# Cross-attention scores computed a second time, transposed, with head pairs packed on 112 rows

## Chip, cores and metric

The kernel runs on one core of a Trainium2 chip. The metric is the device time of one execution in microseconds (us), the median of several runs. A profiled execution gives the trace.

## What is computed

One transformer layer over 16 batches of 256 tokens, width 256, fp32. Context: 77 rows of width 256 per batch.

```
x = x + attention(layernorm(x), context)       # 16 heads of width 16, softmax over 77 keys, biases on q, k, v, o
probs = softmax(layernorm(x) @ router_w)       # 8 experts, the best 2 of each token, weights not renormalized
x = x + sum over the two experts: weight * (silu(h @ gate_w[e]) * (h @ up_w[e])) @ down_w[e]
```

The kernel works with pairs of fp16 numbers (a high and a low part) where fp32 accuracy is needed, so a product takes three fp16 matmuls: high by high, high by low, low by high. The helper three() issues them.

## The kernel before

It is written engine by engine: TensorE (PE), ScalarE (ACT), VectorE (DVE), GpSimd (POOL) and SyncE (SP, which issues most DMAs) each run their own program, in the written order, and wait on semaphores. It has two halves.

**Attention and routing.** batches() runs a pipeline of rounds, 21 for 16 batches; in a round each of six stages has another batch: n loads and projects keys and values, a normalizes x and projects queries, b does scores and softmax, c projects the output and adds the residual, r normalizes again and routes, z scatters rows to expert_rows in DRAM. A batch has eight units of 128 tokens by four heads. For a unit TensorE computes scores with tokens on partitions: the keys of eight heads lie in a block diagonal, k_diag, which eight DMAs (spread_keys) fill, so one product of three matmuls gives four heads (score). VectorE takes the maximum over the keys (maximum) and subtracts it (shift), ScalarE takes exponentials, TensorE transposes the four heads in fp32 (turn_probs), ScalarE rounds them to fp16 (split_probs), a matmul with a negative identity or VectorE forms the low part (take_high, low_probs), and three fp16 matmuls a head weigh the values (weigh_values). A column of ones beside the values gives the sums, by which normalize divides. The order of other work between units is written out in the dictionaries `extra`, `inner`, `outer`.

Layer norm statistics are a chain of 14 small VectorE steps (statistics), issued one at a time by between(). Routing (route_top, combine_weights, take_slots) is small VectorE work; GpSimd copies, subtracts and scatters rows (make_rows, scatter), four indirect DMAs a batch. The weights of expert 0 are split into fp16 parts in twelve pieces, eight in the last rounds and four after them; then ScalarE issues the load of expert 1.

**Experts.** Each expert takes its rows in tiles of 128; TensorE is almost always busy there. This half is the same in both kernels.

Of the kernel before, what the change touches and what calls it, by code (L numbers as in the profile page):

```python
# [23 lines left out]
HG = 4  # L24
UNITS = NT * H // HG
VW = DK + 1
EPS = 1e-5
# [13 lines left out]
EARLY = 8  # L41
# [6 lines left out]
LOW_ON_ACT = (0, 1, 2, 3, 4, 5, 6)  # L48
ROUTE = 3
STAGES = 6  # L50
SCATTER = 2 * NT * 16
HEADS = P // DK
SPREAD = HEADS * 16
# [32 lines left out]
def build(nc, x, ctx_t, w_q, b_q, w_k, b_k, w_v, b_v, w_o, b_o, router_w, gate_w, up_w, down_w, out):  # L86
    rows_dram = nc.dram_tensor("expert_rows", (E * REGION, RW), F32, kind="Internal").ap()
    x_tiles = x.rearrange("(b t p) d -> b p t d", t=NT, p=P)
    out_tiles = out[0:T, :].rearrange("(b t p) d -> b p t d", t=NT, p=P)

    with ExitStack() as stack:
# [14 lines left out]
        minus16 = sb("minus16", [P, P], F16)  # L106
# [16 lines left out]
        bv = sb("bv", [KS, D])  # L123
        bv32 = sb("bv32", [KS, D])
        bo = sb("bo", [1, D])
        bo_wide = sb("bo_wide", [1, D])
        bo_parts = sb("bo_parts", [DK + DK + 1, D], F16)
        row_ones = sb("row_ones", [DK + DK + 1, P], F16)
# [12 lines left out]
        q_hi = sb("q_hi", [P, 2, KC, S], F16)  # L141
        q_lo = sb("q_lo", [P, 2, KC, S], F16)
        cx = sb("cx", [P, KC, KS])
        cx_hi = sb("cx_hi", [P, KC, KS], F16)
        cx_lo = sb("cx_lo", [P, KC, KS], F16)
        k_full = sb("k_full", [P, KC, KS])
        v_full = sb("v_full", [KS, D])
        k_parts = sb("k_parts", [P, 2, KC, KS], F16)
        k_diag = sb("k_diag", [P, 2, 2, KC, P // DK, KS], F16)
        v_parts = sb("v_parts", [KS, 2, 2, H, VW], F16)  # L150

        row_max = sb("row_max", [P, 2, HG])
        probs = sb("probs", [P, 2, HG, KS])
        pt_hi = sb("pt_hi", [KS, 2, HG * P], F16)
        pt_lo = sb("pt_lo", [KS, 2, HG * P], F16)
        inv_sum = sb("inv_sum", [P, H])
# [5 lines left out]
        x2 = sb("x2", [P, NT, D])  # L162
# [13 lines left out]
        slot_of = sb("slot_of", [P, NT, 2, E])  # L176
        slot_f = sb("slot_f", [P, NT, 2])
# [24 lines left out]
        ps_score = [banks[0], banks[1]]  # L202
        ps_probs = [banks[2], banks[3]]
        ps_att, ps_a, ps_r, ps_c = banks[4:8]
# [36 lines left out]
        v_part = sem("v_part")  # L241
        kd_ready = sem("kd_ready")
        kd_clear = sem("kd_clear")
        s_made = sem("s_made")
        max_ready = sem("max_ready")
        shifted = sem("shifted")
        exp_ready = sem("exp_ready")
        p_turned = sem("p_turned")
        pt_hi_ready = sem("pt_hi_ready")
        p_rest = sem("p_rest")  # L250
        lo_by_act = sem("lo_by_act")
        lo_by_dve = sem("lo_by_dve")
# [7 lines left out]
        bo_ready = sem("bo_ready")  # L260
        x2_ready = sem("x2_ready")
# [8 lines left out]
        route_w = sem("route_w")  # L270
        route_s = sem("route_s")
        ones_set = sem("ones_set")
# [7 lines left out]
        row_hi_ready = sem("row_hi_ready")  # L280
        row_ready = sem("row_ready")
        scattered = sem("scattered")
# [31 lines left out]
        def batches(eng, body):  # L314

            for first in range(STAGES):
                body(*[At(first - stage) if first >= stage else None for stage in range(STAGES)])
            with eng.Fori(0, (B - STAGES) // 2) as k:
                for odd in range(2):
                    body(*[At(STAGES + odd - stage, k, 2) for stage in range(STAGES)])  # L320
            for first in range(B, B + STAGES - 1):
                body(*[At(first - stage) if first - stage < B else None for stage in range(STAGES)])

        def early_pieces(c, r):

            return range(EARLY) if r and not c else ()

        def unit(c, b, a, u):


            at, v = (c, u + UNITS) if u < 0 else (b, u) if u < UNITS else (a, u - UNITS)
            return (at, v) if at else None

        def low_done(eng, i, u):

            back, v = divmod(u, UNITS)
            on_act = v in LOW_ON_ACT
            done = [w for w in range(v + 1) if (w in LOW_ON_ACT) == on_act]
            per = len(LOW_ON_ACT) if on_act else UNITS - len(LOW_ON_ACT)
            after(eng, lo_by_act if on_act else lo_by_dve, i.value(per, per * back + len(done)))  # L340

        def of_act(u):

            return len([w for w in LOW_ON_ACT if w <= u])
# [12 lines left out]
        def _(sp):  # L357
# [6 lines left out]
            sp.dma_start(bv[:], b_v.partition_broadcast(KS)).then_inc(r_in, 16)  # L364
# [5 lines left out]
            def load_a(j):  # L370

                after(sp, xn_ready, j.value(NT))
                sp.dma_start(xin[:], x_tiles[bass.ds(j.value(1), 1)].rearrange("a p t d -> p (a t) d")).then_inc(x_in, 16)

                after(sp, cx_lo_ready, j.value(1))
                sp.dma_start(cx[:], ctx_t[bass.ds(j.value(1), 1)].rearrange("a (c p) k -> p (a c) k", p=P)).then_inc(cx_in, 16)

            def store_c(j):

                after(sp, x2_ready, j.value(1, 1))  # L380
                sp.dma_start(out_tiles[bass.ds(j.value(1), 1)].rearrange("a p t d -> p (a t) d"), x2[:]).then_inc(x2_out, 16)
# [6 lines left out]
            def spread_keys(j):  # L388

                par = j.plus % 2  # L390
                after(sp, k_part, j.value(2, 2))
                apart(sp, passed)
                after(sp, s_made, j.value(UNITS, -UNITS))
                apart(sp, passed)
# [4 lines left out]
            def round_of(j):  # L399
                load_a(j)  # L400
                spread_keys(j - 1)
                store_c(j - 3)
                load_c(j - 2)

            sp.wait_ge(kd_clear, 1)
            load_a(At(1))
            spread_keys(At(0))
            load_a(At(2))
            spread_keys(At(1))
            round_of(At(3))  # L410
            with sp.Fori(0, (B - 4) // 2) as k:
                for odd in range(2):
                    round_of(At(4 + odd, k, 2))
            spread_keys(At(B - 1))
            for j in range(B - 3, B):
                store_c(At(j))
                if j + 1 < B:
                    load_c(At(j + 1))
# [8 lines left out]
            sp.wait_ge(const_ready, 9)  # L427
            pad_expert(0)

            sp.wait_ge(scattered, SCATTER * B)  # L430
# [31 lines left out]
        def _(pe):  # L462
# [8 lines left out]
            def turn_x(j):  # L471

                after(pe, xn_ready, j.value(NT, NT))
                after(pe, kv_full, j.value(KC + 1, KC + 1))
# [5 lines left out]
            def project_kv(j):  # L480

                after(pe, cx_lo_ready, j.value(1, 1))
                after(pe, q_lo_ready, j.value(KC))
                for m in range(KC):
                    three(ps_a[:, m * KS:(m + 1) * KS],
                          lambda c: w_hi[:, 1, c, m * P:(m + 1) * P], lambda c: w_lo[:, 1, c, m * P:(m + 1) * P],
                          lambda c: cx_hi[:, c, :], lambda c: cx_lo[:, c, :], KC)
                three(ps_a[0:KS, KC * KS:KC * KS + D], lambda c: cx_hi[:, c, :], lambda c: cx_lo[:, c, :],
# [881 lines left out]
```

## Time and profile before

| | |
|---|---|
| median of 3 runs | 968.82 us (967.0 to 968.85) |
| the profiled execution | 968.31 us |
| span in the trace | 966.6 us |
| TensorE, VectorE, ScalarE, GpSimd busy in the span | 865.7, 620.9, 472.9, 249.0 us |
| chain that ended last | 52% TensorE, 5% DMA, 5% VectorE, 3% ScalarE |

Busy time of TensorE counts overlapping, pipelined matmuls, so it says that an engine had work and not that it ran at its peak. The gap in it near 340 to 384 us divides the two halves.

### The profile page before, as it was taken

The numbers are of one execution on the slowest core, as the hardware profiler recorded it, in microseconds if no ns is written. First come the engines' busy times: TensorE is split into PE (matmuls) and PEld (weight loads), VectorE is DVE, ScalarE is ACT, GpSimd is POOL, SyncE is SP. The second block draws the span as 40 slices with busy tenths as digits, with TensorE's granted clock in tenths as the row PEclk, the third lists the DMA queues.
The fourth block names the chain that finished last, engine by engine and source line by source line (L and its number), as shares of the span: only waits on it lengthen the run. The fifth ranks groups of instructions, "written<-read, shape, count | busy, mean of one in ns | idle before, by whom it ended". The sixth has DMA issues, their size and how long they took to land.

```text
span 966.6 us, 32114 instructions
## 1 busy us (share of the span) xinstructions
PE 865.7 (90%) x12208; PEld 776.2 (80%) x12208; DVE 620.9 (64%) x1943; ACT 472.9 (49%) x903; POOL 249.0 (26%) x299
## 2 busy tenths in 40 slices
PE   1899999999999830999999999999999999999995
PEld 1577777777777620989999999899999989999995
DVE  5688888888888753658457447545745747544443
ACT  2578877888788730535335225333433525322321
POOL 3112443444334333112122112112212212211111
PEclk9999999999999955999999999999999999999999
DMA  6012232223221216162523322522432342222221
GB/s 225 24 42 56 71 97 68 77 64 100 67 77 51 89 40 220 24 186 34 163 53 101 89 56 35 164 33 56 130 63 52 96 122 35 33 33 34 33 33 17
DMA packets 69072, 73.57 MB, mean 76 GB/s; under 512 B 19724, under 2 KB 62810, under 8 KB 69018
## 3 DMA queue, kind: packets, MB, share of 16 engines
q1 hardware_dynamic: 44986, 32.98, 11.8%
q0 software_dynamic: 12944, 17.87, 10.6%
q10 hardware_dynamic: 11088, 22.02, 6.6%
q8 instruction: 32, 0.52, 0.2%
q14 instruction: 22, 0.18, 0.1%
HBM read 45.18 MB, written 26.39 MB: 74 GB/s over the span
## 4 chain that ended last, share of the span: by engine, by line
PE 52%; DMA 5%; DVE 5%; ACT 3%; issue 2%; ACTq 1%; POOL 1%; POOLq 0%; DVEq 0%; SPq 0%
PE bank L466 11%; PE bank L468 11%; PE bank L467 11%; PE bank L656 5%; PE bank L658 5%; PE bank L657 5%; DMA raw<-expert_rows 4%; PE bank L631 2%; DVE e_lo L1075 1%; DVE h_full L1194 1%; DMA expert_rows<-rows,slot_u 1%; ACT h_hi L797 1%; ACT g_act L795 1%; ACT pt_hi L722 1%; DVE h_lo L1200 1%
## 5 line engine op out<-in xcount | busy, mean ns | idle before, releaser
L466 PE MATMUL bank<-xg,e_hi 128*128 128x128 f16 x2176 | 373.6, 220 | 0.7 <-DVE xg L1171 0.6
L467 PE MATMUL bank<-xg,e_hi 128*128 128x128 f16 x2176 | 373.6, 220 | 0.0
L468 PE MATMUL bank<-xg,e_lo 128*128 128x128 f16 x2176 | 373.5, 220 | 0.0
L1340 POOL DMA_INDIRECT out<-y_sb,tok_row x68 | 113.5, 1669 | 473.2 <-DVE y_sb L1189 449.7
L466 PEld LDWEIGHTS bank<-xg,e_hi 128*128 128x128 f16 x2176 | 213.7, 98 | 2.0 <-issue 0.8
L467 PEld LDWEIGHTS bank<-xg,e_hi 128*128 128x128 f16 x2176 | 213.7, 98 | 0.8
L468 PEld LDWEIGHTS bank<-xg,e_lo 128*128 128x128 f16 x2176 | 213.7, 98 | 0.0
L795 ACT ACTIVATE g_act<-bank 128x512 f32<-128x512 f32 x136 | 81.2, 597 | 249.9 <-PE bank L468 234.7
L1194 DVE SCALAR_TENSOR_TENSOR h_full<-bank,g_act 128x512 f32<-128x512 f32 x136 | 94.0, 691 | 130.5 <-ACT g_act L795 122.8
L656 PE MATMUL bank<-e_hi,h_hi 128*128 128x256 f16 x544 | 148.3, 273 | 3.7 <-DVE h_lo L1200 3.7
L657 PE MATMUL bank<-e_lo,h_hi 128*128 128x256 f16 x544 | 148.3, 273 | 0.0
L658 PE MATMUL bank<-e_hi,h_lo 128*128 128x256 f16 x544 | 148.3, 273 | 0.0
L797 ACT ACTIVATE h_hi<-h_full 128x512 f16<-128x512 f32 x136 | 85.7, 630 | 103.7 <-DVE h_full L1194 103.7
L1200 DVE TENSOR_TENSOR h_lo<-h_full,h_hi 128x512 f16<-128x512 f32 x136 | 94.1, 692 | 51.4 <-ACT h_hi L797 48.0
L520 PE MATMUL bank<-ident,probs 128*77 128x128 f32 x512 | 83.2, 286 | 0.0
L754 ACT ACTIVATE pt_lo<-bank 77x512 f16<-77x512 f32 x112 | 65.9, 589 | 28.5 <-PE bank L527 28.4
L716 ACT ACTIVATE probs<-probs 128x308 f32<-128x308 f32 x128 | 58.2, 455 | 37.0 <-DVE probs L952 36.7
L722 ACT ACTIVATE pt_hi<-bank 77x512 f16<-77x512 f32 x128 | 74.2, 580 | 1.1 <-PE bank L520 0.7
L1313 POOL DMA_INDIRECT expert_rows<-rows,slot_u x64 | 66.6, 1040 | 29.0 <-issue 24.1
L1171 DVE COPY xg<-bank 128x512 f16<-128x512 f16 x68 | 28.8, 423 | 69.2 <-PE bank L468 53.9
L946 DVE TENSOR_REDUCE row_max<-bank 128x4 f32<-128x308 f32 x128 | 59.7, 467 | 3.3 <-PE bank L468 1.7
L1075 DVE SCALAR_TENSOR_TENSOR e_lo<-e_stage,e_hi 128x512 f16<-128x512 f32 x96 | 61.4, 683 | 0.0
(172 smaller groups left out, 1699.7 us busy)
## 6 DMA issues: line engine op xcount, KB each, us to landing
raw<-expert_rows SPq DMA_DIRECT2D x68, 132.5 KB, 2.5
e_stage<-in_gate_w ACTq DMA_DIRECT2D x7, 1024.0 KB
e_stage<-in_up_w ACTq DMA_DIRECT2D x7, 1024.0 KB
e_stage<-in_down_w ACTq DMA_DIRECT2D x7, 1024.0 KB
expert_rows<-pads SPq DMA_DIRECT2D x8, 530.0 KB, 3.6
xin<-in_x SPq DMA_DIRECT2D x16, 256.0 KB, 2.8
xres<-in_x SPq DMA_DIRECT2D x16, 256.0 KB, 3.1
out<-x SPq DMA_DIRECT2D x16, 256.0 KB
```

The lines of the kernel that those rows point to most:

```text
L466: pe.matmul(dst, a_hi(c), b_hi(c), start=c == 0, stop=False)
L467: pe.matmul(dst, a_hi(c), b_lo(c), start=False, stop=False)
L468: mm = pe.matmul(dst, a_lo(c), b_hi(c), start=False, stop=ends and c == chunks - 1)
L656: pe.matmul(ps_y[:, 0:D], h_hi[:, f, :], e_hi[:, parity, at:at + D], start=f == 0, stop=False)
L657: pe.matmul(ps_y[:, 0:D], h_hi[:, f, :], e_lo[:, parity, at:at + D], start=False, stop=False)
L658: mm = pe.matmul(ps_y[:, 0:D], h_lo[:, f, :], e_hi[:, parity, at:at + D], start=False, stop=f == FC - 1)
L722: act.activation(pt_hi[:, u % 2, :], ps_probs[u % 2][0:KS, :], ACT.Copy).then_inc(pt_hi_ready, 1)
L795: act.activation(g_act[:, s, :], ps_gate[s][:], ACT.Silu, scale=1.0 / WS).then_inc(silu_ready, 1)
L797: act.activation(h_hi[:, s * FS:(s + 1) * FS, :].rearrange("p f t -> p (f t)"), h_full[:, s, :], ACT.Copy).then_inc(h_hi_ready, 1)
L1194: dve.scalar_tensor_tensor(h_full[:, s, :], ps_up[s][:], H_DOWN, g_act[:, s, :], ALU.mult, ALU.mult).then_inc(h_ready, 1)
L1200: dve.tensor_tensor(h_lo[:, s * FS:(s + 1) * FS, :].rearrange("p f t -> p (f t)"), h_full[:, s, :], h_hi[:, s * FS:(s + 1) * FS, :].rearra ...
L1340: pool.indirect_dma_start(out, bass.IndirectOffsetOnAxis(tok_row[:], 0), y_sb[:], None, compute_op=ALU.add).then_inc(added, 16)
```

## The change

Only the attention half changes.

- **Scores twice.** Queries and keys are written to DRAM (q_dram, k_dram) and read back packed: two heads on 32 rows, three such blocks one above the other (high, low, high for queries; high, high, low for keys), 96 rows, so one matmul gives the whole product. The row scores (score, six units of six or four heads) serve for the maxima alone. The maxima are scaled, rounded to fp16, transposed (turn_max), copied (copy_max) and sent by a DMA (pack_max) into 16 more rows of the queries; constant rows of the keys pick the own head's maximum and subtract it. A matmul on 112 rows per head (score_t) then gives transposed, shifted scores of 256 tokens.
- **Weighting.** ScalarE's exponential of these (two heads at once) is used in fp32 as it is, with fp32 values: one matmul per head and 128 tokens.
- **Biases.** The bias of the values is carried through the output projection once, into the bias of the output.
- **Who does what.** Keys' and values' evacuation goes to ScalarE; rounding of rows, combining weights and placing slots go from VectorE to GpSimd, sums of the router's exponentials to ScalarE. Rows are routed and scattered in one stage.
- **Order.** Stages are now p (statistics of x), n (projections of queries and keys, stores, packs), a (row scores, values), b (transposed scores, weighting), c, r. x2 has two buffers. All twelve early pieces of expert 0 are split in rounds 3 to 5, and the load of expert 1 is issued ahead of the last five rounds.

```diff
-            def spread_keys(j):
-                ...
-                for h in range(HEADS):
-                    own = slice(h * DK, (h + 1) * DK)
-                    sp.dma_start(k_diag[own, par, :, :, h, :], k_parts[own]).then_inc(kd_ready, 16)
+            def store_k(j):
+                after(sp, k_sided, j.value(SIDES, SIDES))
+                after(sp, k_packed, j.value(PACKS))
+                sp.dma_start(k_dram, k_sides[:].rearrange("p l m a k -> p l (m a k)")).then_inc(k_stored, 16)
+            def store_q(j, part, ready):
+                after(sp, ready, j.value(KC, KC))
+                after(sp, q_packed, j.value(PACKS))
+                sp.dma_start(q_dram[:, part, :], q_parts[:, part].rearrange("p m s -> p (m s)")).then_inc(q_stored[part], 16)
+            def pack_max(j):
+                after(sp, max_t_ready, j.value(1, 1))
+                after(sp, st_made, j.value(PAIRS, -PAIRS))
+                sp.dma_start(q_pack[PACKED:FULL, j.plus % 2, :, :],
+                             max_t[:].unsqueeze(1).broadcast_to([H, PAIRS, S])).then_inc(max_packed, 16)
+            def pack_q(j):
+                for block, part in ((0, 0), (2, 0), (1, 1)):
+                    after(sp, q_stored[part], j.value(16, 16))
+                    after(sp, st_made, j.value(PAIRS, -PAIRS))
+                    rows = slice(block * BLOCK, (block + 1) * BLOCK)
+                    sp.dma_start(q_pack[rows, j.plus % 2].rearrange("x (q m) s -> x q (m s)", m=KC),
+                                 q_dram[:, part].rearrange("(q x) w -> x q w", q=QUARTERS)).then_inc(q_packed, 16)
...
+            def body(p, n, a, b, c, r):
+                if p and (p.reg is not None or p.plus):
+                    load_x(p)
+                    load_cx(p)
+                if n:
+                    store_k(n)
+                    store_q(n, 0, q_hi_ready)
+                    store_q(n, 1, q_lo_ready)
+                if c:
+                    store_c(c)
+                    ...
+                if a:
+                    pack_max(a)
+                if n:
+                    pack_k(n)
+                    pack_q(n)
...
+            def score(j, u):
+                if u == 0:
+                    after(pe, q_packed, j.value(PACKS, PACKS))
+                    after(pe, k_packed, j.value(PACKS, PACKS))
+                    after(pe, max_t_ready, j.value(1))
+                else:
+                    after(pe, max_ready, j.value(UNITS, u))
+                for pair in range(first, end):
+                    mm = pe.matmul(ps_score[:, at:at + SIDES * KS].rearrange("p (a k) -> p a k", a=SIDES),
+                                   q_pack[0:PACKED, par, pair, t * P:(t + 1) * P], k_pack[0:PACKED, par, pair, :, :],
+                                   start=True, stop=True)
+            def score_t(j, pair):
+                if pair == 0:
+                    after(pe, max_packed, j.value(16, 16))
+                after(pe, exp_ready, j.value(PAIRS, pair - 1))
+                for side in range(SIDES):
+                    mm = pe.matmul(ps_scores_t[pair % 2][0:KS, side * S:(side + 1) * S], k_pack[0:FULL, par, pair, side, :],
+                                   q_pack[0:FULL, par, pair, :], start=True, stop=True)
+            def weigh_values(j, pair):
+                after(pe, exp_ready, j.value(PAIRS, pair + 1))
+                for side, h in enumerate(heads_of(pair)):
+                    for t in range(NT):
+                        mm = pe.matmul(ps_att[t][:, h * VW:(h + 1) * VW],
+                                       probs_t[:, pair, side * S + t * P:side * S + (t + 1) * P],
+                                       v_own[:, par, h, :], start=True, stop=True)
```

The order of a round after the change, by engine (numbers are units or head pairs; weighing 7 belongs to the batch before):

- TensorE: weigh_values 7 (c), project_v (a), score_t 0 (b), project_k (n), score_t 1, turn_att (c), turn_x (n), weigh_values 0, score 0 (a), score_t 2, weigh_values 1, score 1, project_q (n), score_t 3, project_o (c), score 2, weigh_values 2, score_t 4, score 3, turn_x2 (r), weigh_values 3, score 4, score_t 5, router (r), weigh_values 4, score 5, score_t 6, weigh_values 5, ranks (r), turn_max (a), score_t 7, weigh_values 6.
- VectorE: normalize (c) twice, maximum 0 (a), low_att (c), low_x (n), maximum 1, low_q (n), residual (c), maximum 2, sum_x (c), sum_x (p), then maximum 3, 4, route_top (r), maximum 5 and shrink_max with steps of the statistics between them, take_slots (r), invert_sums (r), early pieces.
- ScalarE: norm (n), full_v (a), exponentials 0 (b), full_k (n), exponentials 1, split_att (c), split_x (n), norm (r), exponentials 2, split_q (n), exponentials 3 and 4, copy_x2 (r), exponentials 5 and 6, router_exp (r), copy_max (a), exponentials 7, early pieces.
- GpSimd: split_k (n), make_rows (r), split_cx (p), combine_weights, place and scatter (r).

## Rows read from the trace of the kernel before

**Rows 1.** Windows: start:end, length, busy us of each engine (instructions), granted clock, DMA share, GB/s.
```profile
216.00:240.00 24.00, 22.56 (x299) 17.69 (x299) 21.23 (x86) 19.49 (x41) 11.44 (x18) 1.00 0.31 90
...
336.00:360.00 24.00, 9.53 (x97) 6.28 (x97) 12.34 (x64) 9.88 (x20) 7.29 (x11) 0.56 0.12 41
```
**Rows 2.** Timeline of SP's queue over one round: start, duration, DMA.
```profile
228.19 0.37 SPq L373 DMA_DIRECT2D xin<-in_x  x1
228.74 0.37 SPq L376 DMA_DIRECT2D cx<-in_ctx_t  x1
229.38 5.09 SPq L397 DMA_DIRECT2D k_diag<-k_parts  x8
...
247.46 0.37 SPq L373 DMA_DIRECT2D xin<-in_x  x1
```
**Rows 3.** Groups by line, 50 to 330 us: busy us, mean ns, idle before.
```profile
L520 PE MATMUL bank<-ident,probs 128*77 128x128 f32 x464 | 75.2, 285 | 0.0
...
L952 DVE TENSOR_TENSOR probs<-bank,row_max 128x308 f32<-128x308 f32 x116 | 54.6, 471 | 0.5
...
L520 PEld LDWEIGHTS bank<-ident,probs 128*77 128x77 f32 x464 | 50.7, 148 | 0.0
```
**Rows 4.** Timeline of TensorE's matmuls, where their starts give the pitch.
```profile
304.67 0.17 PE L468 MATMUL bank<-v_parts,pt_lo 77*128 77x17 f16 x1
304.70 0.64 PE L520 MATMUL bank<-ident,probs 128*77 128x128 f32 x4
305.18 0.60 PE L477 MATMUL bank<-ident,xn 128*128 128x128 f32 x4
...
307.64 0.28 PE L466 MATMUL bank<-xt_hi,w_hi 128*128 128x256 f16 x1
...
308.96 0.29 PE L466 MATMUL bank<-k_diag,q_hi 128*128 128x308 f16 x1
```
**Rows 5.** Timeline of VectorE, where consecutive starts give the pitch.
```profile
235.59 0.69 DVE L981 SCALAR_TENSOR_TENSOR x<-bank,xres 128x512 f32<-128x512 f32 x1 [1.36 <-PE bank L563]
236.20 0.47 DVE L952 TENSOR_TENSOR probs<-bank,row_max 128x308 f32<-128x308 f32 x1
236.59 0.74 DVE L856 BATCH_NORM_STATS2 ln_stats<-x 128x6 f32<-128x256 f32 x2
237.25 0.86 DVE L938 SCALAR_TENSOR_TENSOR q_lo<-bank,bq,q_hi 128x256 f16<-128x256 f32 x2
238.02 0.37 DVE L882 BATCH_NORM_AGGREGATE ln_mv<-ln_stats 128x2 f32<-128x6 f32 x4
...
241.09 0.16 DVE L908 SCALAR_TENSOR_TENSOR ln_rstd<-ln_tmp,ln_rstd 128x4 f32<-128x4 f32 x1
241.29 0.16 DVE L902 TENSOR_TENSOR ln_tmp<-ln_rstd 128x4 f32<-128x4 f32 x1
```
**Rows 6.** Timeline of ScalarE in the same round.
```profile
234.72 0.82 ACT L710 ACTIVATE q_hi<-bank,bq 128x256 f16<-128x256 f32 x2
...
237.54 1.01 ACT L733 ACTIVATE x2t<-bank 128x1024 f16<-128x1024 f16 x1
```
**Rows 7.** Timeline of GpSimd in the same round.
```profile
233.62 1.12 POOL L1301 TENSOR_TENSOR rows<-x2n,rows 128x512 f16<-128x512 f32 x1 [4.13 <-DVE rows L933]
...
235.26 0.32 POOL L1273 CAST cx_hi<-cx 128x154 f16<-128x154 f32 x1 [0.33 <-POOL token_i L1302]
...
236.58 1.04 POOL L1313 DMA_INDIRECT expert_rows<-rows,slot_u  x1 [0.44 <-issue]
237.93 0.98 POOL L1313 DMA_INDIRECT expert_rows<-rows,slot_u  x1 [0.30 <-issue]
```
**Rows 8.** DMA issues, 20 to 345 us: count, size, median us to landing.
```profile
cx<-in_ctx_t SPq DMA_DIRECT2D x15, 77.0 KB, 2.5
```
**Rows 9.** The end of the attention half: a piece of the chain, then TensorE's timeline.
```profile
373.64 6.99 DMA expert_rows<-rows,slot_u
...
384.46 0.60 PE L631 MATMUL bank<-ident,raw 128*128 128x128 f16 x4 [19.27 <-DMA raw<-expert_rows]
```

More of the change, by code:

```diff
@@ new lines, in pack_k @@
+            def pack_k(j):
+                after(sp, k_stored, j.value(16, 16))
+                apart(sp, passed)
+                after(sp, st_made, j.value(PAIRS, -PAIRS))
+                for block, part in enumerate((0, 0, 1)):
+                    rows = slice(block * BLOCK, (block + 1) * BLOCK)
+                    sp.dma_start(k_pack[rows, j.plus % 2].rearrange("x (q m) a k -> x q (m a k)", m=KC),
+                                 k_dram[:, part].rearrange("(q x) w -> x q w", q=QUARTERS)).then_inc(k_packed, 16)
@@ L1089, in between, with run @@
                         next(chain, None)
-                def finish(chain):
-                    for _ in chain:
-                        pass
+                def run(stage, *args):
+                    stage(*args)
+                    between()
                 def start(chain):
                     under_way.append(chain)
-                weights_chain = combine_weights(z, z.plus % 2) if z else None
-                slots_chain = take_slots(z, z.plus % 2) if z else None
-                inner = {2: [(a, low_x)],
-                         3: [(n, lambda j: sum_x(j, 0, xin, x_in, 16, x_summed)),
-                             (r, lambda j: high_rows(j, j.plus % 2))],
-                         4: [(c, residual)]}
@@ L1141, in body, with complete @@
-                while under_way:
-                    under_way = [chain for chain in under_way if next(chain, False) is None]
+                def complete():
+                    while under_way:
+                        under_way[:] = [chain for chain in under_way if next(chain, False) is None]
+                if c and c.reg is None and c.plus == 0:
+                    whole_bias()
+                if c:
+                    normalize(c, 0, between)
+                    normalize(c, 1, between)
@@ new lines, in body @@
+                if a:
+                    maximum(a, 0)
+                if c:
+                    low_att(c)
+                if n:
+                    low_x(n)
+                if a:
+                    maximum(a, 1)
+                if n:
+                    low_q(n)
+                if c:
+                    residual(c)
+                if a:
+                    maximum(a, 2)
+                if c:
+                    sum_x(c, 1, x2[:, c.plus % 2], x2_ready, 1, x2_summed)
+                if p:
+                    sum_x(p, 0, xin[:], x_in, 16, x_summed)
@@ new lines, in body @@
+                if m:
+                    start(statistics(m, p, c))
+                    between()
+                if a:
+                    run(maximum, a, 3)
+                between()
+                between()
+                if a:
+                    run(maximum, a, 4)
+                if r:
+                    start(route_top(r))
+                    between()
+                between()
+                between()
+                if a:
+                    run(maximum, a, 5)
+                    run(shrink_max, a)
```

730 lines of the change are left out of this document (386 added, 344 removed).

## Prediction

> **What bounds the kernel now.** I read the windows first. In the attention half a 24 us stretch holds 22.56 us of TensorE, 21.23 of VectorE, 19.49 of ScalarE and 11.44 of GpSimd, at the full granted clock; when the batches run out, TensorE is busy 9.53 of 24 us and the clock averages 0.56 [rows 1]. The expert half after it is the same code on both sides, so only the time to its first matmul, 384.46 us [rows 9], can move. The SP queue then gives the length of a round, one batch through each stage: the load of x is issued at 228.19 and again at 247.46, so 19.27 us [rows 2]. No wait in a round is long: TensorE carries the round and VectorE is close behind.
>
> **What goes.** Per batch TensorE loses 32 fp32 transposes of probabilities, four in 0.48 us [rows 4], 3.8 us; 96 narrow fp16 matmuls at 0.03 us [rows 4], 2.9; and the correction and the threefold scores. VectorE loses eight subtractions of 0.47 us [rows 3] and much routing; ScalarE loses the splitting of probabilities. SP loses eight key DMAs a round (5.09 us of issue [rows 2]) and gets ten stores and packs. These engines were full, so this much would be worth several us a round if nothing else took their place.
>
> **What TensorE gets.** 256 columns cost 0.11 us (twelve matmuls from 307.64 to 308.96 [rows 4]). Transposed scores are 16 of 256 columns, 1.8 us; row scores 16 of 154, by proportion 1.1. Kept projections, transposes and routing are 5.8 us by the same pitches (32 matmuls of 256 columns for q, v and o at 0.11, eight fp32 transposes at 0.12, some 1.3 for the narrow rest). That makes 8.7. The 32 fp32 weighting matmuls have no row: fp32 is seen only in transposes. From below they cost what a narrow fp16 one does, 0.03; from above, a load and a matmul of the fp32 group end to end, 0.148 + 0.285 = 0.43 [rows 3]. The nearest row is the fp32 pitch, 0.12, but that is a transpose; I take 0.2, 6.4 us, a sum of 15.1. Both ends stay: 9.7 to 22.5.
>
> The Trainium skill ("FP8 and Floating Point Precision", TensorE Precision Notes) has a true fp32 matmul make four passes through the array. Four times 0.03 would be 0.12 and a sum of 12.5; four times the fp32 pitch 0.48 and 24. No run so far shows a non-transposing one.
>
> **The new round is a ring.** The maxima of batch a reach q_pack by a DMA, and behind that DMA in SP's queue stand the packs of the next batch, without which its first row score can't start. There is one bank of row scores, so each unit's score also waits for the maximum of the unit before, and VectorE takes its other work between them. I walk it from the first row score, t = 0; VectorE pitches come from [rows 5].
> - Row score to VectorE 0.40. Maxima over 462 elements: 308 elements have a pitch of 0.39, so 0.56. Maximum 0, low_att 0.61, low_x 0.61, maximum 1: 2.74.
> - low_x ends at 2.25; project_q 1.32 and its latency to 3.8 [rows 4]; split_q 0.82 [rows 6]; low_q can't start before 4.7. VectorE stands 2.0 us.
> - low_q 0.77, residual 0.61, maximum 2 0.39, two statistics inputs 1.32, aggregation 0.37: 8.2. Maximum 3 and three dependent steps of 0.20: 9.35. Maximum 4, 9.9; route_top with steps between, 11 small operations at about 0.13: 11.35. Maximum 5, a step and shrink_max: 12.15.
> - Ranks, two small transposes, latency: 12.6. copy_max, like one split_q, half of 0.82 and start-up: 13.1.
> - SP: reaction 0.2. A DMA behind a wait is issued 0.55 after the one before it (228.19 to 228.74 [rows 2]), one without at about its own 0.41; a four-dimensional one takes 5.09 / 8 = 0.64 [rows 2], the dear end. pack_max, three of pack_k, three of pack_q: the last starts 3.2 later, 16.3 (17.6 at 0.64). A landing takes 2.5 us [rows 8]. The next first row score is at 18.8, or 20.1 at the dear end.
>
> SP waits on x2 and on the stored q before it gets here, all past by 9. Queued behind pack_max and the packs are only the next x and context, which have 5 us to spare.
>
> Inside those 18.8, TensorE: score_t 7, weighings 6 and 7, project_v, then score_t 0 at the landing of the maxima, 13.3 + 2.5 = 15.8; project_k, ScalarE's full_k behind an exponential, turn_x at 17.5, weighing 0 to 18.8. The two ways meet, and a weighing dearer than 0.2 decides at once.
>
> **GpSimd has a ring as well.** It now places and weighs the rows after VectorE's take_slots (13.4), then scatters, then splits the next keys, then makes the next rows. A 154-element copy takes 0.32 us, the subtraction of rows 1.12 and one scatter 1.35 with its gap [rows 7]. Two weights and five placing steps at 0.33: 2.4. Four scatters: 5.3. Keys: two splits and two sided copies, with waits 2.6. Rows: index, copy, subtraction, with waits 2.7. So rows stand at 26.4; transposes, copy_x2 (1.01 [rows 6]), router, route_top, ranks and slots add 5.7 with the slack used. The ring is 18.7: just as long. Without waits between its steps it would be 17.5; with 0.3 us at each of ten, 20.5.
>
> **Fill and drain.** The first row score comes near 30 us by my estimate: constants and the first statistics to 16, projections at the start's slow clock to 24, then a store and a pack, each with its landing. Three short rounds of 16, 16.5 and 18.5 reach 81. Eleven full rounds of 18.8 reach 288. The load of expert 1 is now issued there, in the midst of packs and a scatter. Before, it met the last scatter, which landed 6.99 us after its issue [rows 9] against 2.5 otherwise, so I price the meeting at 4.5, moved and not saved: 292.5. One round without a new x, 18, then 10 to batch 12's slots: 320.5. GpSimd's ring without keys sets the last three: 10.4 and 4.3, 14.7 each, 364.6. Placing 2.4, scatters and landing 6.8, raw rows and reaction 3.4: the experts start at 377.2. The twelve early weight pieces lie in the filling rounds, where VectorE and ScalarE wait for packs; uncovered they'd cost 12 x 0.61, the pitch of a 512-element operation [rows 5], 7 us. Against 384.46 that is 7.3 us less, and 968.31 - 7.3 = **961.0 us** (the median shown, 968.82, lies 0.5 above the profiled execution). Of that, 0.47 x 11 = 5 come from the rounds.
>
> **Rivals.** (1) *The rings hold, as summed*: 961, by itself 950 to 969. For it: two rings and TensorE's way agree on 18.8. Chance 0.44.
> (2) *fp32 weighting makes TensorE the bound*. From 0.2 us per matmul on, each 0.1 lengthens the weighings 6, 7 and 0 in the ring by 1.2. At 0.43 the sum of 22.5 sets the round, 3.7 us over 18.8 in 11 rounds: 1002. For it: an fp32 load alone takes 148 ns [rows 3], the pitch of five narrow fp16 matmuls. Against: only 17 columns move. Chance 0.16. The four passes of the Trainium skill's page above are this rival's case, if they come at the fp32 pitch.
> (3) *GpSimd's ring decides*, at 20.5: 1.7 x 11 and three drains of 1.5 more, 961 + 19 + 4.5 = 985 (it decides once its waits pass 0.1 us each more than summed). For it: seven small operations in a chain, each waiting on its own semaphore. Against: scatters already run at an even pitch. Chance 0.14.
> (4) *The rings are shorter*: waits overlap better, the packs' landing hides some of TensorE's way, and the round comes to 17. 1.8 x 11 less: 941. For it: of the 18.8 VectorE works for only some 13 (its pitches above, the two normalizations and the rest of the statistics). Chance 0.16.
> (5) *The change moves the work and not the end*: round 19.3 by SP's issues at the middle of their bounds, 961 + 5.5, within 0.2%: 967. Chance 0.10.
>
> **Numbers.** A measurement of this kernel tells 0.2%, some 1.9 us, from no change. Faster: 0.40 of case 1 and all of case 4, 0.56. Same: 0.02 of case 1 and case 5, 0.12. Slower: 0.02 of case 1 and cases 2 and 3, 0.32. The range reaches from below case 4 to just above case 3, 938 to 990; it leaves out most of case 2's dear end and a little of case 4.
>
> **What would show it.** In the changed profile: x loads 18.8 us apart in the loop; VectorE standing 2 us ahead of low_q; TensorE's score_t 0 waiting for the DMA of the maxima and the first row score for that of the queries; a pitch near 0.2 us in the weighting group; rows made about 7 us after the round's first row score, with GpSimd idle some 5 us a round; the last scatter landing in 2.5 us and a late pack where expert 1 loads. The prediction is wrong if the fp32 matmuls cost over 0.3, if packs land later than 3 us among the scatters, or if TensorE's waits pull its granted clock down as the empty stretch at 336 us shows, where everything on it would double.

## The result and the profile after

The changed kernel takes **1055.46 us** (1053.81 to 1057.1, eight runs) against 968.19 (967.0 to 970.37, eight runs) for the kernel before: ratio **1.0899 [1.0886, 1.0911]**, slower by 87 us. The prediction was 961.0, in a range of 938 to 990: wrong in sign and outside the range. The profiled execution took 1055.47 us with a span of 1053.7.

The windows of the changed kernel answer to [rows 1], with the same columns: TensorE, its weight loads (PEld), VectorE, ScalarE, GpSimd (the number ahead of the last two is the granted clock: 1.00 is 2.4 GHz, 0.50 is 1.2).

```profile
216.00:240.00 24.00, 22.11 (x191) 19.71 (x190) 13.12 (x53) 11.80 (x27) 12.21 (x24) 0.78 0.44 128
...
264.00:288.00 24.00, 22.24 (x174) 20.15 (x174) 11.59 (x49) 10.85 (x25) 10.75 (x21) 0.71 0.32 92
...
384.00:408.00 24.00, 24.00 (x139) 22.53 (x137) 9.56 (x41) 8.03 (x18) 7.34 (x14) 0.50 0.26 74
408.00:432.00 24.00, 23.46 (x138) 21.61 (x137) 7.50 (x39) 8.15 (x19) 7.79 (x17) 0.50 0.17 49
```

VectorE and ScalarE have come down to half of each window, as the change meant; GpSimd, which took over work, stays at some 11 us. TensorE has not come down: it is busy for 22 of 24 us with far fewer instructions (174 against 299), and its clock, 1.00 before, is 0.71 in the loop (0.78 in one window) and 0.50 behind it. In the window at 384 it stays at 0.50 though TensorE is busy for all of the 24 us. SP's queue gives the round, and answers to [rows 2]:

```profile
238.44 0.40 SPq L393 DMA_DIRECT2D xin<-in_x  x1
...
259.01 0.63 SPq L419 DMA_DIRECT2D q_pack<-max_t  x1
259.90 1.33 SPq L429 DMA_DIRECT2D k_pack<-packed_keys  x3
261.35 1.30 SPq L439 DMA_DIRECT2D q_pack<-packed_queries  x3
263.23 0.40 SPq L393 DMA_DIRECT2D xin<-in_x  x1
```

This round is 24.8 us; the ten loads of x from 120.45 to 335.94 are 23.9 apart in the mean, where 18.8 was summed. Inside the round, windows of 1 us:

```profile
261.00:262.00 1.00, 1.00 (x7) 1.00 (x6) 0.00 (x0) 0.00 (x0) 0.51 (x1) 0.50 0.78 155
...
268.00:269.00 1.00, 1.00 (x13) 1.00 (x11) 0.82 (x2) 1.00 (x3) 1.00 (x2) 1.00 0.00 0
269.00:270.00 1.00, 0.38 (x5) 0.18 (x4) 1.00 (x3) 0.22 (x1) 1.00 (x3) 1.00 0.00 0
...
271.00:272.00 1.00, 1.00 (x6) 0.74 (x5) 0.00 (x0) 0.00 (x0) 0.76 (x2) 0.50 0.18 59
...
274.00:275.00 1.00, 1.00 (x12) 0.91 (x11) 0.65 (x2) 0.11 (x1) 0.00 (x0) 1.00 0.37 128
```

The mean of 0.71 is a mean of two levels. From 257 to 266 the level is 0.50, and in the window at 261 VectorE and ScalarE stand still while TensorE is busy throughout. The same matmuls at both levels, which answer to [rows 3, 4] (the second fence is TensorE's timeline; each fp32 matmul is recorded as two instructions, and starts give the pitch):

```profile
L608 PEld LDWEIGHTS bank<-v_own,probs_t 77*128 77x128 f32 x1024 | 181.2, 268 | 0.9
L608 PE MATMUL bank<-v_own,probs_t 77*128 77x17 f32 x1024 | 178.9, 315 | 0.0
```

```profile
258.88 3.44 PE L608 MATMUL bank<-v_own,probs_t 77*128 77x17 f32 x16
262.16 0.41 PE L519 MATMUL bank<-w_hi,cx_hi 128*77 128x256 f16 x1
...
266.97 0.96 PE L608 MATMUL bank<-v_own,probs_t 77*128 77x17 f32 x8
267.78 0.37 PE L574 MATMUL bank<-k_pack,q_pack 96*128 96x154 f16 x3
...
270.07 0.28 PE L519 MATMUL bank<-xt_hi,w_hi 128*128 128x256 f16 x1 [0.70 <-DVE xt_lo L1073]
```

Eight weightings (16 instructions) take 3.28 us from 258.88 to 262.16, 0.41 each, at 1.2 GHz; four take 0.81 from 266.97 to 267.78, 0.20 each, at 2.4. The prediction's 0.2 was right, at a clock that the kernel has for less than half of the round.

The end of the attention half, which answers to [rows 9], in TensorE's timeline:

```profile
369.61 0.56 PE L574 MATMUL bank<-k_pack,q_pack 96*128 96x154 f16 x3 [5.62 <-DMA q_pack<-packed_queries]
...
473.75 0.61 PE L743 MATMUL bank<-ident,raw 128*128 128x128 f16 x4 [12.23 <-DMA raw<-expert_rows]
```

The experts start at 473.75 us, 89.3 later than before (384.46); they then take 580.0 us against 582.1. The whole loss lies ahead of that line.

### The profile page after: what moved, and what is told of

Read it like the earlier page. It is cut to its first block, busy times and chain, and to the rows that moved or that the text cites. A ratio compares the mean times of both kernels' runs of the same rounds, so it can differ in the third digit from the quotient of the medians.

```text
span 1053.7 us, 29795 instructions
## 1 busy us (share of the span) xinstructions
PE 947.9 (90%) x11238; PEld 883.0 (84%) x11238; DVE 539.0 (51%) x1640; ACT 398.8 (38%) x775; POOL 302.5 (29%) x427
## 4 chain that ended last, share of the span: by engine, by line
PE 45%; DMA 4%; DVE 3%; ACT 2%; issue 1%; ACTq 1%; POOL 0%; POOLq 0%; DVEq 0%; SPq 0%
PE bank L519 10%; PE bank L521 10%; PE bank L520 10%; PE bank L768 5%; PE bank L770 5%; PE bank L769 5%; DMA raw<-expert_rows 3%; PE bank L743 1%; DVE h_full L1299 1%; ACT h_hi L943 1%; ACT g_act L941 1%; DVE e_lo L1176 1%; DVE h_lo L1305 1%; ACTq L331 0%; DMA expert_rows<-rows,slot_u 0%
## 5 line engine op out<-in xcount | busy, mean ns | idle before, releaser
L608 PEld LDWEIGHTS bank<-v_own,probs_t 77*128 77x128 f32 x1024 | 181.2, 268 | 0.9
L608 PE MATMUL bank<-v_own,probs_t 77*128 77x17 f32 x1024 | 178.9, 315 | 0.0
L844 ACT ACTIVATE probs_t<-bank 77x512 f32<-77x512 f32 x128 | 75.4, 591 | 106.0 <-PE bank L594 104.8
L1086 DVE TENSOR_REDUCE row_max<-bank 128x6 f32<-128x462 f32 (+1 forms) x96 | 55.3, 577 | 86.6 <-PE bank L574 86.3
L594 PE MATMUL bank<-q_pack,k_pack 112*77 112x256 f16 x256 | 70.6, 374 | 1.6 <-DMA q_pack<-max_t 1.6
L1448 POOL DMA_INDIRECT expert_rows<-rows,slot_u x64 | 63.8, 997 | 28.6 <-issue 17.6
L768 PEld LDWEIGHTS bank<-e_hi,h_hi 128*128 128x128 f16 x544 | 53.2, 98 | 9.9 <-DVE h_lo L1305 5.2
```

The source lines that it names most:

```text
L608: mm = pe.matmul(ps_att[t][:, h * VW:(h + 1) * VW], probs_t[:, pair, side * S + t * P:side * S + (t + 1) * P], v_own[:, par, h, :], start= ...
L768: pe.matmul(ps_y[:, 0:D], h_hi[:, f, :], e_hi[:, parity, at:at + D], start=f == 0, stop=False)
```

## Experiments

Theory at the start: TensorE is the bound because its clock falls. Rivals: the fp32 weighting is too dear by itself; waits for the ring of maxima and packs stretch the round (alone, or by pulling the clock down). Rounds below are means of nine intervals of x loads from about 110 us on, which gives 19.4 for the kernel before and 23.9 after.

**e1, weighting in fp16.**
```diff
-        v_own = sb("v_own", [KS, 2, H, VW])
+        v_own = sb("v_own", [KS, 2, H, VW], F16)
-        probs_t = sb("probs_t", [KS, PAIRS, SIDES * S])
+        probs_t = sb("probs_t", [KS, PAIRS, SIDES * S], F16)
```


> The changed kernel with probabilities and values rounded once to fp16, so the weighting is one fp16 matmul per head and 128 tokens (the low parts are left out). Theory A (the fp32 weighting of 17 columns leaves TensorE at half clock, and at half clock its work sets the round): TensorE then has some 11 us of work at full clock, the granted clock in the batches rises from 0.71 to above 0.9, the round goes from 24.7 us to that of the rings, 18.8 to 19.5, the time to 955 to 975. Theory B (TensorE's waits pull the clock down, not the weighting): TensorE has less to do and waits more, the clock stays at 0.5 to 0.75, round about 21, time about 1000. Theory C (the weighting's work alone is too much, the clock matters little): 6.4 us less of TensorE's work at the same 0.71, round about 19, about 970.

Measured: 1001.13 us, 1.0341 [1.0287, 1.0395], rounds of 20.8. A window of it:

```profile
216.00:240.00 24.00, 17.70 (x150) 13.80 (x149) 11.89 (x49) 11.85 (x28) 11.97 (x22) 0.64 0.41 119
```

With TensorE busy 17.7 of 24 us the clock is hardly better: 0.64 to 0.86 in the windows from 96 to 312 us, 0.75 in the mean. The fp32 weighting is about 54 of the 87 us, but what is left is slower than before, at a low clock still. Clock, rounds and time are what theory B forecast, the one of the waits, and TensorE does wait more here (for maxima up to 1.5 us); by itself e1 can't tell the two apart.

**e2, wider fp32 columns, and e4, fp32 weighting in the kernel before.**
```diff
-VW = DK + 1
+VW = 2 * DK
```


> The changed kernel with 32 instead of 17 columns of values per head (15 of them ones that nobody reads): the same count of matmuls and weight loads, almost twice the moving columns. Theory A, if the columns that move decide the clock: the same work raises the clock above 0.71, the time falls below 1030 though no instruction is saved. Theory A, if the fp32 loads decide it: 1055, clock 0.71. Theories B and C: 1055 to 1060, clock 0.71.

Measured: 1055.87 us, 1.0906 [1.0875, 1.0938], clock 0.71: 32 columns for 17 change nothing, nor do they change the pitch (four weightings in 0.82 us from 267.21 to 268.03).

```diff
-        pt_hi = sb("pt_hi", [KS, 2, HG * P], F16)
+        pt_hi = sb("pt_hi", [KS, 2, HG * P])
...
-                    mm = three(ps_att[:, h * VW:(h + 1) * VW], ...
+                    mm = pe.matmul(ps_att[:, h * VW:(h + 1) * VW], pt_hi[:, u % 2, g * P:(g + 1) * P],
+                                   v_parts[:, par, 0, h, :], start=True, stop=True)
...
```
The steps that formed the low parts of the probabilities (take_high, low_probs) go with it.

> The kernel before with the weighting alone done in fp32 (32 fp32 matmuls of 17 columns a batch, 0.2 us each at full clock, in place of 96 of fp16 at 0.03; the correction matmuls and the low parts of the probabilities go, the values are used in fp32). Nothing waits on DRAM here and TensorE's waits are short. Theory A: the clock in the batches falls clearly below 1.0 here too, and the time rises by more than the work, above 1010. Theory B: clock 1.0; 6.4 - 2.9 - 1.5 = 2 us a round more at most, 16 x 2 = 32, 1000. Theory C: the same 1000.

Measured: 981.62 us, 1.0139 [1.0061, 1.0218], rounds of 20.8, and of 20.1 where the clock is 1.00 throughout (217.44 to 237.54). Two windows and TensorE's timeline:

```profile
120.00:144.00 24.00, 23.91 (x203) 21.10 (x202) 16.60 (x68) 13.24 (x29) 8.36 (x16) 0.86 0.22 64
...
240.00:264.00 24.00, 23.91 (x234) 21.44 (x232) 19.43 (x78) 15.64 (x33) 9.26 (x15) 1.00 0.23 66
```

```profile
216.02 0.96 PE L542 MATMUL bank<-v_parts,pt_hi 77*128 77x17 f32 x8
216.83 0.64 PE L520 MATMUL bank<-ident,probs 128*77 128x128 f32 x4
```

The same 0.20 us a weighting, and the clock is 1.00 in all but two of the windows from 96 to 336 us. In the old order each four weightings are followed by four fp32 transposes of 128 columns, and the scores are threefold. In the other two windows it is 0.86, at the same busy 23.91 us, and the rounds there are 23.3 us. So fp32 weighting with the old rest costs 14 us, within the bound of theories B and C (1000), and theory A in its first form, that this weighting by itself halves the clock, falls.

**e3, useless wide matmuls, and e12, useless narrow ones** between the weightings of the changed kernel (24 and 72 a batch).
```diff
                         mm = pe.matmul(ps_att[t][:, h * VW:(h + 1) * VW],
...
+                        if (side, t) != (SIDES - 1, NT - 1):
+                            pe.matmul(ps_att[t][:, H * VW:512], w_hi[:, 0, 0, 0:P], w_hi[:, 0, 0, 0:512 - H * VW], start=True, stop=True)
```


> The changed kernel with 24 useless fp16 matmuls of 240 columns a batch put between the fp32 weighting matmuls (their sums go to unread columns of the same banks). 2.6 us more work a round at full clock. Theory A: the clock rises towards 1.0 and the round shortens in spite of it, to 20 to 22 us; 990 to 1020. Theory B: the waits are as they were, the clock stays, 24 x 0.2 us more a round: 1055 + 60 = 1115. Theory C: 2.6 to 5 us more a round, 1090 to 1120.

> The changed kernel with useless matmuls in the same 24 places a batch as in the filled kernel, but each 240-column matmul is replaced by three of 16 columns, which at 0.03 us each take about as long. Theory N (the wide columns raise the granted clock, not that gaps are closed or that the rounds are longer): clock stays near 0.71, the 72 narrow matmuls cost 2.2 us a round at 2.4 GHz and about 3 at the mean clock; rounds of 26 to 28 us, 1075 to 1105 us. Theory M (any work in those places keeps the clock up): clock 0.73 to 1.00 and rounds of 19 to 22.5 us in part of the batches, 1005 to 1020 us.

Measured: e3 1011.3 us, 1.0446 [1.0353, 1.0539], rounds of 21.2; e12 1069.51, 1.1044 [1.1026, 1.1063], rounds of 25.1. A window of e3, then one of e12:

```profile
192.00:216.00 24.00, 21.97 (x262) 19.84 (x260) 16.31 (x77) 13.38 (x32) 11.88 (x23) 1.00 0.45 127
```

```profile
264.00:288.00 24.00, 22.91 (x231) 20.76 (x231) 11.06 (x43) 10.38 (x21) 10.88 (x20) 0.71 0.37 105
```

Work that nobody needs makes the kernel 44 us faster if it is 240 columns wide, and 14 us slower if it is 16 wide in the same places, with the same stationary operand. What goes with it in the traces is the granted clock. Where e3's clock is 1.00, its rounds (201.80 to 220.88) are 19.1 us, with the filling in them. The time and rounds of e12 fell short of what theory N put (1075 to 1105 us, 26 to 28); its clock, near 0.71, is N's.

**e9, no waits for packs, and e10, the same with e3's filling.** From batch 2 on the packs go to buffers that nobody reads; the scores are those of batches 0 and 1.
```diff
-                sp.dma_start(q_pack[PACKED:FULL, j.plus % 2, :, :],
+                sp.dma_start((q_pack if kept(j) else q_aside)[PACKED:FULL, j.plus % 2, :, :],
...
-                    after(pe, q_packed, j.value(PACKS, PACKS))
+                    if kept(j):
+                        after(pe, q_packed, j.value(PACKS, PACKS))
...
```


> The changed kernel, but from the third batch on the packs go to buffers that nobody reads, and TensorE computes the scores from the packs of the first two batches without waiting for a pack (so the output's scores are not the batch's own). All stores, packs and matmuls remain; only TensorE's two waits for packs (row score 0 and transposed score 0) are gone. Theory A (TensorE's granted clock is low because of its stream itself, mostly narrow matmuls and many small waits for VectorE and ScalarE; waits for packs are rare): clock stays near 0.71, rounds 23.5 to 24.6 us, raw rows load at 455 to 476, 1035 to 1056 us. Theory B (the waits for packs pull the clock down each round, and without them it stays at 2.4 GHz): rounds 17 to 18.5 us, clock over 0.95, raw rows load before 390, under 970 us.

> The same without waits for packs, with the 24 useless 240-column matmuls a batch between the weighting matmuls. Where the clock is 2.4 GHz, theory R (the ring of maxima, SP's issues and landings holds the filled round at 19.1 us) expects rounds of 17.2 to 18.2 us, TensorE's 15.1 us and 24 times 0.11, and a time 15 to 35 us under the filled kernel's 1011. Theory S (the chain of maxima on VectorE, or GpSimd's rows, hold it and not the packs): rounds of 19 us as before, 1000 to 1015 us.

Measured: e9 1043.29 us, 1.0794 [1.0762, 1.0825], rounds of 24.0; e10 979.07, 1.0093 [1.0064, 1.0121], rounds of 19.1. A window of e9, then one of e10:

```profile
264.00:288.00 24.00, 22.24 (x175) 20.18 (x175) 11.88 (x49) 10.72 (x25) 11.04 (x21) 0.71 0.34 96
```

```profile
216.00:240.00 24.00, 21.68 (x245) 19.52 (x244) 14.82 (x55) 12.94 (x30) 15.52 (x28) 1.00 0.44 132
```

e9 is the changed kernel over again: its ring of packs neither sets the round nor pulls the clock down. (It tells of packs alone: the waits for VectorE stay.) e10's time came where theory R put it, but for another reason: its rounds are the 19.1 us that e3 has at full clock too, and not 17.2 to 18.2, so the packs don't hold those either; it gains because its clock is 1.00 in every window from 120 to 336 us, where e3's falls to 0.73 in some. As the waits for packs are all that e10 takes from e3, these do cost clock once the filling is there; two in e3's nine rounds, 2.4 us together, are for query packs.

**e6, e8 and e7, the ring at a higher clock.** e6 is e1 with e3's filling and 28 more useless wide matmuls; e8 adds three tiny loads on SP ahead of pack_q; e7 has ScalarE issue pack_max.
```diff
+                for k in range(3):
+                    sp.dma_start(scratch[:, k, :], x[k * BLOCK:(k + 1) * BLOCK, 0:2]).then_inc(scratched, 16)
...
```


> The same with probabilities and values rounded once to fp16 (one fp16 matmul per head and 128 tokens; the low parts are left out), which takes some 5 us of TensorE's work a round away at full clock and leaves 15.5. Ring theory (at full clock the chain through maxima, SP's packs and the first row score sets the round, 18.8 as predicted): clock near 1.0, round 18.6 to 19.4, 960 to 975. Rival D (at full clock TensorE's own list sets the round, the ring was priced too dear): round 16 to 17.5, 930 to 950.

> As e6_fp16w_fill2, with three tiny useless loads issued by SP between the packs of the keys and those of the queries, some 1.2 to 1.4 us of issue. Ring theory: the first row score comes later by that, the round lengthens by 1.0 to 1.4, some 12 to 18 us in all. Rival D: no change within 3 us.

> As the run before, with the DMA of the maxima issued by ScalarE right behind copy_max, so SP's queue issues the packs without it. Ring theory: the last pack is issued 0.6 to 0.9 us sooner, the round shortens by as much, some 8 to 12 us in all against the run before. Rival D: no change within 3 us.

Measured: e6 994.36 us, 1.0291 [1.0274, 1.0308], rounds of 20.4; e8 1015.19, 1.0487 [1.0453, 1.0521], rounds of 22.3; e7 1019.51, 1.0511 [1.0454, 1.0567], rounds of 22.6. Waits of TensorE from 150 to 380 us (total, times, longest), of e6, e8 and e7:

```profile
PE bank L574 <- DMA q_pack<-packed_queries: 4.2, 2, 3.1
...
PE bank L608 <- ACT probs_t L857: 2.0, 7, 0.3
```

```profile
PE bank L583 <- DMA q_pack<-packed_queries: 16.1, 8, 3.8
```

```profile
PE bank L598 <- ACT probs_t L847: 10.8, 10, 1.3
```

None of the three met its expectation in full. e6's clock is 0.83 to 0.93 in the windows of its rounds, not near 1.0, and its time lies above both ranges. In these rounds it waits for no pack (its two waits are at 324.87 and 343.68, behind them), and most for maxima (16.9 us); so the ring of packs doesn't set them. But it is close: some 1.3 us more of issuing on SP lengthen the round by 1.9, with eight waits for packs of 12.8 us in e8's rounds, at a clock like e6's. That cost 21 us where 12 to 18 was expected. e7's expectation fell altogether: ScalarE now waits for the last transposed score ahead of exponentials 7, and TensorE waits 1.1 us a round for those, which it didn't in e6. With e6's filling and the fp32 weighting (e5) the time was 1010.16, no better than e3, where 990 to 1005 was expected.

**e13, e14, e15: TensorE's order.** Open was whether the fall starts with the short waits for VectorE, as the 0.70 us at 270 above, or with the narrow stream. e13 puts project_q behind score_t 3 and project_o, and row scores 4 and 5 later; e14 adds e3's filling; e15 is e13 with VectorE's low_q behind maximum 2.
```diff
-                if n:
-                    project_q(n)
                 if b:
                     score_t(b, 3)
                 if c:
                     project_o(c)
+                if n:
+                    project_q(n)
...
```


> The changed kernel with TensorE's order altered at two places, the work the same: project_q comes behind score_t 3 and project_o (so the low part of x has 2 us more), and row scores 4 and 5 come behind the router with score_t 5, and behind score_t 6 (so the maximum before each has more time). Theory W (the short waits for VectorE pull the granted clock down): without most of them the clock rises to 0.85 or more, rounds fall to 19 to 22 us and the time to 1000 to 1030 us. Theory N (the stream of narrow matmuls does it, with or without waits): clock stays at 0.65 to 0.75, rounds shorten at most by the waits, some 1.5 us, to 22.5 to 24.5 us, 1030 to 1056 us.

> The same order with the 24 useless 240-column matmuls a batch between the weighting matmuls. In the filled kernel the clock fell behind a wait for a pack and behind short waits. Theory W: with fewer waits it stays over 0.95 in the loop, rounds of 18.5 to 19.5 us, 975 to 995 us. Theory N: the filling decides and the waits don't; clock 0.73 to 1.00 as before, rounds of 19 to 22.5 us, 1000 to 1015 us.

> The reordered kernel with VectorE's low part of the queries (low_q) moved behind the residual and maximum 2, so that row score 3 shouldn't wait 1.8 us; no useless matmuls, the same work as the changed kernel. Theory W (waits pull the clock down): with no wait over 0.7 us left the clock rises to 0.85 or more and rounds fall to 18 to 21 us, 985 to 1020 us. Theory N (the narrow stream falls by itself): clock 0.65 to 0.75 and rounds of 22.5 to 24.5 us with TensorE over 95% busy, 1030 to 1060 us.

Measured: e13 1064.5 us, 1.0991 [1.093, 1.1053]; e14 1059.99, 1.0934 [1.0905, 1.0963]; e15 1040.58, 1.0687 [1.0655, 1.0719]; all with 0.64 to 0.72 in the windows from 96 to 336 us. e13 and e14 lie above the ranges of both theories. The order made one longer wait in place of the short ones (e14, TensorE's timeline):

```profile
231.57 0.38 PE L574 MATMUL bank<-k_pack,q_pack 96*128 96x154 f16 x3 [1.72 <-DVE row_max L1088]
```

Behind such a wait the clock falls even with the filling (1.00 in the window at 230 us, 0.50 in that at 232), which cost e14 all of e3's gain. So waits do count, and e15, where 0.97 us were left, didn't tell them from the stream. (e15 with the filling, e16, took 1028.71, where 970 to 995 was expected if order and filling work together; with the fp16 weighting, e17, 989.15, next to the 990 to 1005 of theory N.)

**e18, the last wait moved too.** VectorE does maxima 3 and 4 earlier.
```diff
                 if a:
                     maximum(a, 2)
+                    maximum(a, 3)
                 if n:
                     low_q(n)
                 if c:
                     sum_x(c, 1, x2[:, c.plus % 2], x2_ready, 1, x2_summed)
+                if a:
+                    maximum(a, 4)
...
```


> The reordered kernel with VectorE's maxima 3 and 4 moved ahead, maximum 3 behind maximum 2 and maximum 4 behind the first sum, so that row scores 4 and 5 find them done; no useless matmuls, the same work. Theory W (a wait of about 1 us starts each fall of the clock): without it the clock stays over 0.85 and rounds come to 17 to 20 us, 960 to 1010 us. Theory N (the narrow stream falls by itself within the round): clock 0.65 to 0.75, TensorE busy all but all of the time, rounds of 22 to 23.5 us, 1025 to 1045 us.

Measured: 1037.79 us, 1.0739 [1.0702, 1.0776], rounds of 23.4. Its windows of 1 us and a piece of its TensorE timeline:

```profile
231.00:232.00 1.00, 1.00 (x7) 1.00 (x6) 0.00 (x0) 0.74 (x2) 0.91 (x3) 0.52 0.12 42
232.00:233.00 1.00, 1.00 (x12) 1.00 (x13) 0.15 (x1) 1.00 (x3) 0.72 (x2) 1.00 0.35 127
...
241.00:242.00 1.00, 1.00 (x13) 0.99 (x12) 1.00 (x3) 0.05 (x1) 0.00 (x0) 1.00 0.79 261
242.00:243.00 1.00, 1.00 (x8) 1.00 (x8) 0.75 (x7) 0.54 (x1) 0.00 (x0) 0.60 0.69 188
243.00:244.00 1.00, 0.41 (x2) 0.29 (x2) 0.96 (x9) 0.15 (x2) 0.00 (x0) 0.50 0.57 198
```

```profile
238.87 1.02 PE L608 MATMUL bank<-v_own,probs_t 77*128 77x17 f32 x8
...
240.67 1.00 PE L608 MATMUL bank<-v_own,probs_t 77*128 77x17 f32 x8
...
241.89 1.51 PE L608 MATMUL bank<-v_own,probs_t 77*128 77x17 f32 x8
245.00 0.19 PE L659 MATMUL bank<-both,before 128*128 128x8 f16 x1 [1.59 <-DVE both L1157]
```

TensorE is busy from 229 to 243, 0.98 in one of these windows and 1.00 in the others, and the clock falls at 242, in the midst of the weightings and *before* the wait at 243.4. It had risen at 232, behind the projections of v and k and the transposes of that round. The next round repeats it: up at 252, down at 262, with TensorE at 0.98 or more between. So no wait is needed: TensorE's own stream is enough, and the time and the rounds lie in theory N's ranges. Which of its matmuls does it isn't separated; with the fp16 weighting (e1, e17) the clock is low too, but TensorE waits there.

The Trainium skill ("TensorE: Matmul & The Clock Gate", HAM oscillation) tells of the clock falling back where TensorE stands between groups of matmuls, there for a DMA. e14 agrees, behind its 1.72 us for VectorE; e18 does not, as it falls at a busy share of 1.00, and there the measurement decides.

**e11, the fp16 weighting in the kernel before**, as the best that the runs point to: e4's edit with fp16 tiles. It leaves out the low parts of probabilities and values in the weighting.


> The kernel before, with probabilities and values of the weighting in fp16 alone: the low parts of both, and two of the three matmuls a head, are left out. TensorE loses 64 narrow matmuls a batch of 0.03 us, 1.9, and the correction matmuls, VectorE six or so subtractions of 0.47 us, 2.8 of its 17 to 18 us a round. If TensorE's work sets its round of 19.27, it comes to 16.9 to 17.8 over some 16 rounds: 930 to 948 us. Rival (the chain of routing and statistics or a lower granted clock takes its place): rounds of 18.8 or more, 958 to 970 us.

Measured: **940.51 us, 0.9714 [0.9701, 0.9727]**, faster than both kernels, rounds of 18.1 (19.4 before). A window:

```profile
216.00:240.00 24.00, 21.30 (x228) 16.77 (x225) 21.58 (x85) 16.95 (x37) 11.03 (x18) 1.00 0.26 76
```

It falls into the expected 930 to 948, though not by the expected rounds of 16.9 to 17.8: VectorE, 21.6 of 24 us, is now the fullest engine.

## Why the prediction was wrong

**The step that failed** is the sum of TensorE's round: "That makes 8.7 ... 6.4 us, a sum of 15.1". Its prices were read from rows at full clock [rows 4], or chosen between such rows (the 0.2), and added as if that clock were given. In the changed round TensorE is busy for 22.2 of 23.9 us; 15.1 at a mean clock of 0.71 would be 21.3. So the work was sized about right and the clock wrong, and a TensorE that was to meet the ring at 18.8 stands alone as the bound. The possibility stood among what would make the prediction wrong, tied to waits, with no chance and no price, and with the wrong cause: e9 shows that it takes no wait for a pack, and e18 that it takes no wait at all. Of the rivals, the second had the bound right (TensorE, 1002) and the reason wrong: the weightings cost 0.20 and not 0.43, and everything else on TensorE got dearer with them.

**Where the 96.5 us lie** by which the experts start later than forecast (473.75 against 377.2). The query packs of batches 0, 3, 14 and 15 are issued at 26.63, 94.78, 358.17 and 386.88. The three short rounds take 68.2 for 51: 17.2 (one of their rows, in the last section, has the pitch of 1.2 GHz). Eleven rounds take 263.4 for 206.8: 56.6. The round with the load of expert 1 takes 28.7 for 22.5: 6.2. From the last batch's first row score (391.98) to the experts it is 81.8 for 66.7: 15.1, with the clock at 0.50. The rest is 1.4 at the first score and its landing.

**What held.**
- The fp32 weighting, 0.20 us at full clock, here and in e4. This was a choice between bounds of 0.03 and 0.43, so in part luck. The Trainium skill's four passes ("FP8 and Floating Point Precision", TensorE Precision Notes) would by estimate have been 0.12 from the narrow pitch or 0.48 from the fp32 one; the trace shows neither, but two instructions of 0.10.
- SP's way: the maxima are issued at 259.01 and the last of the query packs some 0.4 before 262.65, 3.2 later, as summed; the maxima land in 2.4 us for 2.5 [rows 8].
- The meeting of expert 1's load with the packs: TensorE waits 5.62 us at 369.61, where 4.5 was priced.
- The full-clock round in number only: 19.1 in e3, with its filling, for 18.8. e10 has the same 19.1 without waits for packs, so there it isn't the summed ring of packs that sets it, and the agreement is luck. How much of it is filling isn't measured.

**What else missed.** VectorE waits 3.2 us ahead of low_q, not 2.0, and GpSimd 9.7 us a round for the router's exponentials, not 5 (answers to [rows 5, 7]):

```profile
273.77 0.88 DVE L1080 SCALAR_TENSOR_TENSOR q_parts<-bank,bq,q_parts 128x256 f16<-128x256 f32 x2 [3.21 <-ACT q_parts L822]
```

```profile
282.62 0.22 POOL L1421 TENSOR_TENSOR weight<-both,expl 128x16 f32<-128x16 f16 x1 [9.66 <-ACT expl L879]
```

Both follow a slow TensorE. TensorE doesn't wait for GpSimd in the loop; what VectorE's wait costs by delaying the maxima isn't separated. In the loop TensorE waits for no pack at all, where the prediction had it wait for two a round. In the rounds of other runs such waits show where TensorE has less to do or a higher clock: 3.7 us for query packs over seven rounds of e1, 2.4 over two of e3, 12.8 over eight of e8. How fast this change would be with the clock at 2.4 GHz and no filling stays open: no run reached that.

## What to carry to other kernels

When a change takes wide matmuls out of TensorE's stream and leaves narrow ones, price the new stream at both levels of the clock, and give the lower one a chance. Read the granted clock beside the busy time in every window: 22 of 24 us of busy TensorE went with 1.00 before and with 0.71 after. And try the cheap half of a change in the old order first: here one fp16 product in place of three, with the low parts left out, was worth 28 us, and the whole restructuring cost 87.

## What the runs showed of the hardware

- Useless wide matmuls made a kernel faster: 1011.3 for 1055.46 us with 24 more a batch of 240 columns; 1069.51 with 72 more of 16 columns.
- The granted clock can fall in a stream that the profile shows as busy throughout: in e18 at 242 us, after ten windows of 1 us at 1.00, each with TensorE at 0.98 or more.
- A true fp32 matmul of 17 columns is recorded as two instructions and takes 0.20 us at 2.4 GHz and 0.41 at 1.2, against 0.03 for an fp16 one [rows 4]; with 32 columns (e2) it takes 0.20 at 2.4 GHz too.
- The granted clock in a trace can be absent at the start. The changed kernel's windows give 1.00 from 48 to 72 us, but its weightings there have the pitch of the low level: four weightings (eight instructions) from 49.84 and the next matmul at 51.40, 0.39 us a weighting. The Trainium skill ("TensorE: Matmul & The Clock Gate", Seeing it yourself) warns that such events can be unreliable; the trace agrees.

```profile
49.84 1.72 PE L608 MATMUL bank<-v_own,probs_t 77*128 77x17 f32 x8
51.40 0.55 PE L574 MATMUL bank<-k_pack,q_pack 96*128 96x154 f16 x3
```
